# The expert hidden layer's split matmuls: three half-row passes for a pair of jobs, or two full-row passes for each job

**Trace summary.** How to read it: one execution, slowest core, us unless ns; L and a number is a source line. 1 busy time by engine, 2 the same in 40 slices (tenths; PEclk the granted TensorE clock), 3 DMA queues, 4 the chain that set the end, 5 groups by cost and what they waited for, 6 DMA issues and landing times. The chain is left out here.

```text
span 3227.9 us, 42933 instructions
## 1 busy us (share of the span) xinstructions
PE 2982.9 (92%) x15968; PEld 1707.3 (53%) x15968; DVE 1823.9 (57%) x3444; ACT 1517.6 (47%) x2859; POOL 1620.7 (50%) x699
## 2 busy tenths in 40 slices
PE   7968599999999999999999999997766999999996
PEld 6856355554455554455554455542654555555653
DVE  3345587886588875578775688730451332333333
ACT  2123045566655666556666556665222334333332
POOL 1011045778857779567789567798641101111110
PEclk9989599999999999999999999998888999999998
DMA  4445734456934457634558444454775101111000
GB/s 182 173 165 200 147 93 102 106 119 145 188 109 122 114 123 161 159 104 111 123 117 190 117 106 109 109 122 102 272 273 168 49 5 53 53 53 53 26 27 14
DMA packets 132869, 384.14 MB, mean 119 GB/s; under 512 B 12160, under 2 KB 28032, under 8 KB 111168
## 3 DMA queue, kind: packets, MB, share of 16 engines
q0 software_dynamic: 36576, 223.63, 26.8%
q1 hardware_dynamic: 89792, 147.61, 16.6%
q10 hardware_dynamic: 6304, 10.26, 1.0%
HBM read 122.98 MB, written 80.74 MB: 63 GB/s over the span
## 5 line engine op out<-in xcount | busy, mean ns | idle before, releaser
L850 ACT ACTIVATE pT<-s_bank 128x512 f32<-128x512 f32 (+5 forms) x2176 | 1089.2, 581 | 754.2 <-PE s_bank L1013 543.0
L873 DVE TENSOR_REDUCE row_max<-m_bank 128x1 f32<-128x512 f32 (+4 forms) x2240 | 1258.8, 626 | 306.3 <-PE m_bank L966 168.6
L788 POOL TENSOR_TENSOR part_sum<-part_sum,pT 128x2048 f32<-128x2048 f32 x236 | 1103.3, 4675 | 119.2 <-ACT pT L850 111.6
L1013 PE MATMUL s_bank<-q_sb,k_sb 104*128 104x512 f32 (+3 forms) x2176 | 865.4, 427 | 48.9 <-DMA q_sb<-q_sb 28.3
L966 PE MATMUL m_bank<-k_sb,q_sb 96*128 96x512 f32 (+4 forms) x2240 | 811.8, 407 | 26.2 <-DMA k_sb<-kT_lo 20.9
L1013 PEld LDWEIGHTS s_bank<-q_sb,k_sb 104*128 104x128 f32 x2176 | 413.4, 192 | 326.7 <-ACT pT L850 210.5
L966 PEld LDWEIGHTS m_bank<-k_sb,q_sb 96*128 96x128 f32 x2240 | 423.4, 196 | 210.5 <-DVE row_max L873 119.1
L1030 PE MATMUL o_bank<-pT,v_sb 128*32 128x512 f32 (+5 forms) x4352 | 503.4, 580 | 0.0
L1416 POOL TENSOR_TENSOR f_var_eps<-f_mean_var,eps 128x4 f32<-128x4 f32 x8 | 1.6, 203 | 567.5 <-DVE f_mean_var L1576 567.5
L788 POOL TENSOR_TENSOR part_sum<-pT 128x2048 f32<-128x2048 f32 x28 | 127.9, 4567 | 270.0 <-ACT pT L850 219.0
L1030 PEld LDWEIGHTS o_bank<-pT,v_sb 128*32 128x32 f32 (+1 forms) x4352 | 113.9, 110 | 230.7 <-issue 147.8
(11 more groups left out here) (192 smaller groups left out, 3401.4 us busy)
## 6 DMA issues: line engine op xcount, KB each, us to landing
moved_sum<-pT POOLq DMA_DIRECT2D x168, 1024.0 KB, 7.0
q_sb<-qT_hi SPq DMA_DIRECT2D x64, 256.0 KB, 5.0
k_sb<-kT_hi SPq DMA_DIRECT2D x48, 256.0 KB, 8.6
x_in<-in_x SPq DMA_DIRECT2D x8, 1024.0 KB, 5.7
qT_hi<-q_hi POOLq DMA_DIRECT2D x8, 1024.0 KB, 4.7
qT_lo<-q_lo POOLq DMA_DIRECT2D x8, 1024.0 KB, 6.7
q_sb<-qT_lo SPq DMA_DIRECT2D x32, 256.0 KB, 4.6
aT<-o_sb ACTq DMA_DIRECT2D x32, 256.0 KB, 5.1
```

The lines of the kernel that those rows point to most:

```text
L788: pool.tensor_tensor(total, pT[:, slot(S - 1), :, q0:] if j and kt == 1 else total, pT[:, slot(S), :, q0:], ALU.add).then_inc(pool_added, 1)
L850: act.activation(pT[0:rows, slot(S), item, q0:], s_bank[(HG * S + item) % S_RING][0:rows, q0:], ACT.Exp, scale=SCALE).then_inc(exp_done, 1)
L873: dve.tensor_reduce(row_max[:, j % 2, r, h, c:c + 1], m_bank[p % M_BANKS][:, 0:n], AX_X, ALU.max).then_inc(unit_max, 1)
L1013: mm = pe.matmul(out[:, q0:], k_sb[0:R_END, h, at:at + P], q_sb[j % QBUFS][0:R_END, h, q0:], start=True, stop=kt < 4 * j)
```

**Old kernel.**

| | before |
|---|---|
| median of 3 executions | 3221.46 us |
| lowest to highest | 3217.73 to 3229.52 us |
| the profiled execution's own time | 3229.52 us |
| its span in the profile | 3227.9 us |
| mean granted TensorE clock, as a share of full speed | 0.957 |
| TensorE matmul busy | 2982.9 us (92%), 15968 instructions |
| TensorE weight load busy | 1707.3 us (53%) |
| VectorE busy | 1823.9 us (57%) |
| ScalarE busy | 1517.6 us (47%) |
| GpSimd busy | 1620.7 us (50%) |

**Task.**

```python
flat = sigmoid(inputs_embeds @ W_enc + b_enc)            # (4096, 1024)
cont = flat @ W_s2c + b_s2c                              # (4096, 64)
gate = ...                                               # top 2 of softmax(cont @ Wr + br)
h = jax.nn.relu(jnp.einsum('tm,emh->eth', cont, W1) + b1[:, None, :])   # W1 (8, 64, 512)
y = jnp.einsum('eth,ehm->etm', h, W2) + b2[:, None, :]
expert_out = jnp.einsum('etm,te->tm', y, gate)
spikes_moe = sigmoid(expert_out @ W_c2s + b_c2s)
decoded = spikes_moe @ W_dec + b_dec                     # then a layernorm
```

**Modification.** The two parts of W1 are laid out in another way. Each expert's 64 rows now stand in both halves of the partitions; ScalarE rounds all 128 rows to the high part, and VectorE then overwrites the lower 64 with the low part. One matmul over all 128 rows so makes high W1 by `c` plus low W1 by `c`, and a second one does the same with the low part of `c`, which adds the fourth cross product. `hidden` handles one job with two such matmuls and is called twice for each q. At the start of the stage W1 is read twice from HBM, by four transfers into the tiles `y` and `hT`, and there are two rounding steps and two subtractions instead of one each; a subtraction works on 64 partitions.

```diff
--- before.py
+++ after.py
@@ -1328,9 +1328,8 @@
         stats, mean_var = t.sb("f_stats", [P, 4, 6]), t.sb("f_mean_var", [P, 4, 2])
         var_eps, rstd = t.sb("f_var_eps", [P, 4]), t.sb("f_rstd", [P, 4])
         ring, acc = t.banks(RING, "ring"), t.banks(4, "acc")
-        w1_hi, w1_lo = w1_parts[:, 0:PAIR], w1_parts[:, PAIR:2 * PAIR]
-
-        small_loaded, w1_loaded = t.sem("small_loaded"), t.sem("w1_loaded")
+
+        small_loaded, w1_loaded = t.sem("small_loaded"), [t.sem("w1_loaded0"), t.sem("w1_loaded1")]
         built, const_ready = t.sem("f_built"), t.sem("f_const_ready")
         w1_hi_ready, w1_lo_ready = t.sem("w1_hi_ready"), t.sem("w1_lo_ready")
         x_loaded = [t.sem("f_x_loaded0"), t.sem("f_x_loaded1")]
@@ -1430,9 +1429,10 @@
                     act.dma_start(dst, src).then_inc(small_loaded, 16)
 
                 act.wait_ge(x_loaded[0], 32)
-                w1 = w["W1"].rearrange("(p k) m n -> k m p n", k=2)
-                for k in range(2):
-                    act.dma_start(hT[k * M:(k + 1) * M, :, :], w1[k]).then_inc(w1_loaded, 16)
+                for n, stage in enumerate((y, hT)):
+                    for top in (0, M):
+                        act.dma_start(stage[top:top + M, :, :], w["W1"][n * E // 2:(n + 1) * E // 2].rearrange("e m n -> m e n")
+                                      ).then_inc(w1_loaded[n], 16)
 
                 def body(b, u, before, last):
                     def spikes_in(block, m, src):
@@ -1471,10 +1471,11 @@
                 for m in range(AHEAD):
                     act.wait_ge(ring_done, m + 1)
                     act.activation(sT[:, m], ring[m % RING][:, :], ACT.Sigmoid, bias=be_col[:, m:m + 1]).then_inc(ring_free, 1)
-                act.wait_ge(w1_loaded, 32)
-                act.activation(w1_hi, hT[:, :, :], ACT.Copy).then_inc(w1_hi_ready, 1)
-
-                act.wait_ge(w1_lo_ready, 1)
+                for n, stage in enumerate((y, hT)):
+                    act.wait_ge(w1_loaded[n], 32)
+                    act.activation(w1_parts[:, n * E // 2:(n + 1) * E // 2, :], stage[:, :, :], ACT.Copy).then_inc(w1_hi_ready, 1)
+
+                act.wait_ge(w1_lo_ready, 2)
                 blocks(act, body)
 
             @block.vector
@@ -1484,8 +1485,10 @@
                 dve.memset(base_e[:, :, :], 2.718281828459045).then_inc(const_ready, 1)
                 dve.wait_ge(built, 3 + E)
                 dve.tensor_copy(select[:, :, :], sel_f[:, :, :, :].rearrange("p a b c -> p a (b c)")).then_inc(const_ready, 1)
-                dve.wait_ge(w1_hi_ready, 1)
-                dve.tensor_tensor(w1_lo, hT[:, :, :], as_f32(w1_hi), ALU.subtract).then_inc(w1_lo_ready, 1)
+                for n, stage in enumerate((y, hT)):
+                    low = w1_parts[M:P, n * E // 2:(n + 1) * E // 2, :]
+                    dve.wait_ge(w1_hi_ready, n + 1)
+                    dve.tensor_tensor(low, stage[M:P, :, :], as_f32(low), ALU.subtract).then_inc(w1_lo_ready, 1)
                 dve.wait_ge(small_loaded, 16 * SMALL_LOADS)
 
                 def body(b, u, before, last):
@@ -1640,19 +1643,17 @@
                         to_cont(m)
                     encode_next(0)
 
-                    def hidden(q):
-
-                        p, c = q // EC, q % EC
-                        dst = [bank(("w1", 2 * q + k)) for k in range(2)]
-                        if q == 0:
-                            pe.wait_ge(w1_lo_ready, 1)
+                    def hidden(k):
+
+                        p, c, half = k // (2 * EC), k % (2 * EC) // 2, k % 2
+                        dst = bank(("w1", k))
+                        if k == 0:
+                            pe.wait_ge(w1_lo_ready, 2)
                             pe.wait_ge(c_lo_ready, b + 1)
-                        for n, (ww, part) in enumerate(((w1_hi, 0), (w1_hi, 1), (w1_lo, 0))):
-                            for k in range(2):
-                                rows = slice(k * M, (k + 1) * M)
-                                mm = pe.matmul(dst[k][:, :], ww[rows, p, c * P:(c + 1) * P], c_parts[rows, part], start=n == 0, stop=n == 2)
-                                if n == 2:
-                                    mm.then_inc(ring_done, 1)
+                        for part in range(2):
+                            mm = pe.matmul(dst[:, :], w1_parts[:, 2 * p + half, c * P:(c + 1) * P], c_parts[:, part],
+                                           start=part == 0, stop=part == 1)
+                        mm.then_inc(ring_done, 1)
 
                     def expert_out(q):
 
@@ -1687,7 +1688,8 @@
                     for q in range(E * EC // 2):
                         if 2 * q == GATE_AT:
                             spread_gates()
-                        hidden(q)
+                        hidden(2 * q)
+                        hidden(2 * q + 1)
                         if q == 0:
                             router()
                         if q:
```

**Forecast.** TensorE was taken to bound the expert stage. +29 us for passes, -3.4 for hand-over, 0 to +3 at the start, less part of the 0.21 us, made +23 us: 3245 us, range 3226 to 3256.

**After the run.** New time over old: 1.0064, so slower.

The changed kernel takes 3243.68 us (median of 4 executions, 3243.47 to 3246.81), the kernel before 3223.01 us (4 executions too, 3217.73 to 3229.52). The ratio is 1.0064, with a 95% interval from 1.0052 to 1.0077: 20.7 us slower.

The account below looks back on a forecast made before the run.

Parts of the forecast that it names:

- The pass is the unit, not the instruction: Hidden matmuls in the expert stage: three passes per pair become four, 0.23 us more for each of 128 pairs, +29 us.
- About 0.21 us for entering and leaving the group: Each pair's hidden matmul group: 0.21 us beyond its passes; part may belong to the half-row form and go, so +23 us overall.
- Earlier hand-over gives back 3.4 us: Each job's drain starts before its partner is done, closing the 0.42 us wait ahead of a block's last expert output: -3.4 us.
- The start of the stage costs 0 to 3 us: Stage start: VectorE's second subtraction, against ScalarE's 5.50 us idle for TensorE, and the doubled W1 read: 0 to +3 us.
- The strongest way to the other side: Half-row form causes all 0.21 us plus 0.15 us of the expert output: -17 us, 3202 us with the 3.4; faster 0.07.

**Why the range held, and which steps of the prediction missed.**

The main cause of the 20.7 us is one more pass of 512 columns through TensorE for each pair of jobs. The six half-row matmuls of before ran two at a time, one in the upper and one in the lower 64 rows of the array, so they were three passes; the four full-row ones are four. The group of hidden matmuls of a pair went from 0.90 to 1.13 us, 0.23 us for each of 128 pairs, 29 us. Two runs show it. With a fourth product added to the old half-row form, and nothing else changed, the group took the same 1.13 us and the kernel 3250.13 us against 3223.95. With all six matmuls put into the upper half, same count and same shape, the group took 1.58 us instead of 0.90. TensorEngine Tiling of the Trainium skill, in the section "Tiling Modes", says that tiles of the array operate independently; the 0.90 us and the 1.58 us bear this out.

Point by point:

- *The pass is the unit, not the instruction; six become four but three passes become four: +29 us.* Right, and to the size. The full-row pace that it was worked out from, 2.75 us for twelve matmuls, is still 2.76 us.
- *About 0.21 us for entering and leaving the group, part of which belongs to the half-row form and goes.* The size is right. That a part of it goes, for which some 4 us were taken off the sum, is wrong. 1.13 - 4 x 0.229 is 0.21 us: the full-row form keeps all of it. The half-row form with four products has the same 1.13 us, so it never owned any of it. TensorEngine Tiling of the Trainium skill says in the same section that a change of the tiling mode drains TensorE. The trace agrees in so far as both forms stand beside an expert output that works on 64 columns; no run here took that neighbour away.
- *Earlier hand-over gives back 3.4 us, the 0.42 us ahead of each block's last expert output.* The mechanism was right and the term too small. That wait did go, 3.0 us in all, but so did a second one of the same kind, 3.6 us in all ahead of the first hidden matmuls behind the gates, where a job now needs one free bank instead of two. With the changed kernel's four matmuls issued and handed over in pairs again, 4.2 us of this second wait and 0.8 us of the first were back, and the first seven blocks took 5.2 us more.
- *Left out of the sum: the wait for the gates.* It fell from 6.8 to 2.8 us. A longer stretch of TensorE work ahead of the gates hides more of the chain on VectorE and GpSimd that makes them; with the fourth product in the old half-row form, which changes nothing else, it fell to 3.0 us as well. So some 4 us of the 29 us came back this way.
- *The start of the stage costs 0 to 3 us.* It cost 3.4 us, from 52.5 to 55.9 us up to the first hidden matmul. The second subtraction cost nothing, as forecast: ScalarE still idled 2.76 us for TensorE ahead of the sigmoid behind it. The doubled read did it all. With only the read doubled, TensorE's wait for ScalarE's first sigmoid was 13.8 us, against 9.1 us before and 13.6 us in the changed kernel.

The sum, by what was measured: 29 for the passes, 13.4 - 2.8 = 10.6 back from the three waits, 3.4 for the start, +21.8 us. The medians say +20.7; in the two profiled executions the stage grew by 18.7 us, 3 us less than the sum. The forecast of +23 was 29 for the passes, 3.4 back, some 1.5 for the start, and some 4 us off for a part of the 0.21 us. Those 4 us did not come, but 7.2 us of returned waits that it had left out did, and the start cost 2 us more. That these nearly cancel is luck. One piece is not settled: in the last block nothing was lost (92.9 us from `c_f` to the end before, 92.6 us after), in one execution of each. With the fourth product in the old form it was 94.3 us. Before, TensorE waited 4.1 us there for the gates, and the granted clock was 0.50 through the 8 us from 3150 to 3158; in the changed kernel the wait was 2.8 us and the clock 0.78 and 0.79 in the like stretches. That fits, but no run was made for it.

The strongest way to the other side, that the half-row form caused the 0.21 us and made the expert output dearer by 0.15 us as well, is refuted: the group kept its 0.21 us, and the expert output is 1.01 us with either form. No row stood behind the 0.15 us.

**What to carry to other kernels.**

Count TensorE's work in passes of the moving columns, not in matmuls: two matmuls of 64 rows on disjoint halves of the array cost one pass here, and packing them into one full-row matmul gains nothing unless it lowers the count of passes. With three of four cross products needed, two halves side by side spend three passes on two jobs, and stacking high and low in the rows spends four, the fourth on a product that nobody asked for. What can be kept of such a change is apart from it: handing over each job's bank as soon as that job is done gave back 5.2 us over seven blocks, and a doubled load at the stage's start made the last small load beside it land some 4 us later.

**What the runs showed of the hardware that was not expected.**

The order of the half-row matmuls in the program does not matter for their overlap, at least over a group of six. With three for the upper half ahead of three for the lower half, in the compiled program too, they still started in twos, and the group took 0.90 to 0.91 us as with the alternating order. TensorE: Matmul & The Clock Gate of the Trainium skill says under "The mechanism" that matmuls start and end in the program's order. By that rule two passes more would have been left exposed and the group would have taken some 1.36 us; the measurement decides, and it says 0.90 to 0.91.

TensorE's granted clock can fall while the engine is busy without a gap. With all six matmuls in the upper half, the engine was busy for all of the 19.04 us from 2797.73 to 2816.77 us, and the granted clock was 0.50, its lower level of 1.2 GHz: the group took 2.86 us instead of 1.58 and the expert output 1.90 instead of 1.01. No pause came before it: TensorE had been busy for all of the 21.5 us up to the block's first hidden group, with full-row encoder matmuls at its end, at a clock of 1.00; in the next 4.30 us, with the first two hidden groups, the clock was 0.89, and from then on 0.50. The 16 DMA engines were fully busy at that moment, but they were so as well at 2763 to 2769 us of the kernel before (share 1.03), where the clock was 1.00. It did not fall in every block: it fell in three of the eight, and in the last it was 0.50 through the 64 us from 3236 to 3300 us, with TensorE busy for 62.42 of them. In the six other profiled kernels here, whose hidden matmuls use all the rows, it was 1.00 from 2490 to 3130 us. That the idle half of the rows is the reason is not shown; the fall was seen in one execution of one kernel. But the time of such a run must not all be read as passes: some 54 us of it here were not.
